# Causal attention of layer 0: one stacked score product, and row sums applied at the end

### What does this kernel compute?

```python
qw = qp[:, :, idx, :].reshape(bsz, H, seq_len, QKD)
kw = kp[:, :, idx, :].reshape(bsz, KV, seq_len, QKD)
bias = r[None, :] / (r[:, None] + 1)
bias = jnp.where(mask, bias, -jnp.inf) / tau
scores = jnp.einsum('bhqd,bhkd->bhqk', qw, kw) * scale + bias
m = jnp.max(scores, axis=-1, keepdims=True)
e = jnp.exp(scores - m)
denom = jnp.sum(e, axis=-1, keepdims=True)
p = jnp.where(denom > 0, e / jnp.where(denom > 0, denom, 1.0), 0.0)
out = jnp.einsum('bhqk,bhkd->bhqd', p, vs)
out = out * v_emb1 + (1.0 - out) * v_emb0
return out @ Wo.T
```

### What was edited?

The 128 partitions now hold three strips of 32 features, the parts of the split product stacked: queries as first, second, first and keys as first, first, second, so that one product gives all three terms. The position bias lies in three further rows (96 to 98), written once into both query and key buffers by twelve transfers. Rounding of the next group's pieces goes from ScalarE to GpSimd, and each piece loads three times. The probabilities stay unnormalised; the row sums of all units are kept, inverted at the end, turned, spread over the eight rows of a head with a product and multiplied with the output.

```diff
-                nc.tensor.matmul(out[:, 0:w], queries, keys[0][:, b * HALF:b * HALF + w], start=True, stop=False)
-                done = nc.tensor.matmul(out[:, 0:w], queries, keys[1][:, b * HALF:b * HALF + w],
-                                        start=False, stop=not diagonal)
+                for m, part in enumerate(keys):
+                    done = nc.tensor.matmul(out[:, 0:w], queries, part[:, b * HALF:b * HALF + w], start=m == 0,
+                                            stop=m == len(keys) - 1 and not diagonal)
...
-            pe.wait_ge(self.scaled, self.UNITS * g + n + 1)
+            pe.wait_ge(self.scaled if self.normalised else self.exped, self.UNITS * g + n + 1)
...
+            to = at if self.normalised else self.UNITS * g + n
             nc.scalar.activation(self.p[:, n % 4, 0:w], scores[:, 0:w], ACT.Exp, bias=self.negmax[:, at:at + 1],
-                                 accum_out=self.rowsum[:, at:at + 1]).then_inc(self.exped, 1)
+                                 accum_out=self.rowsum[:, to:to + 1]).then_inc(self.exped, 1)
...
-            if self.exists(n, last):
+            if self.normalised and self.exists(n, last):
                 pool.wait_ge(self.inverted, self.UNITS * g + n + 1)
...
-            if self.exists(n, last):
+            if self.normalised and self.exists(n, last):
                 dve.wait_ge(self.exped, self.UNITS * g + n + 1)
...
-    ROUND_AT = {13: (0, 1), 14: (2,), 15: (3,), 20: (4,), 22: (5,)}
-    SPLIT_AT = {14: 0, 15: 2, 16: 3, 22: 4, 24: 5}
-    FIRST_KEYS_AT = 14
+    ROUND_AT = {}
+    SPLIT_AT = {13: 0, 14: 1, 15: 2, 17: 3, 20: 4, 22: 5}
+    FIRST_KEYS_AT = None
...
+    def pool_step(self, pool, g, s, last):
+        if last:
+            return
+        if s in self.SPLIT_AT:
+            i = self.SPLIT_AT[s]
+            self.piece_ready(pool, g + 1, i)
+            if g:
+                pool.wait_ge(self.att.scored, 32 * g)
+            first, whole, _ = self.parts(g + 1, i)
+            self.nc.gpsimd.tensor_copy(first[0:3 * self.ROWS], whole).then_inc(self.rounded, 1)
+            pool.wait_ge(self.rounded, 6 * (g + 1) + i + 1)
+            done, count = (self.k_split, g + 2) if i == 1 else (self.split, 5 * (g + 1) + self.split_order(i))
+            self.split_piece(pool, g + 1, i).then_inc(done, 1)
+            pool.wait_ge(done, count)
...
-            sp.wait_ge(irow_ready, 1)
-            for i in range(8):
-                at = 64 * (i % 2) + F
-                sp.dma_start(qs[at:at + 1, i // 2, :], irow[:]).then_inc(i_loaded[i], 16)
+            sp.wait_ge(bias_step, 5)
+            sp.wait_ge(zeroed, 1)
+            for i in range(2):
+                for at, (mine, other) in enumerate(((0, 2), (1, 2), (0, 3))):
+                    row = slice(3 * F + at, 3 * F + at + 1)
+                    sp.dma_start(att.q[i][row, :, :].bitcast(F32),
+                                 oG[0:1, mine:mine + 1, :].to_broadcast([1, 4, T])).then_inc(bias_loaded[i], 16)
+                    sp.dma_start(att.k[i][0][row, :].bitcast(F32), oG[0:1, other, :]).then_inc(bias_loaded[i], 16)
...
-                for i in range(8):
-                    at = 64 * (i % 2)
-                    sp.dma_start(qs[at:at + F, i // 2, :],
-                                 q_rows[:, bass.ds((4 * g + i // 2) * NB, NB), :]).then_inc(q_loaded[i], 16)
+                for h in range(4):
+                    for m in range(3):
+                        sp.dma_start(qs[m * F:(m + 1) * F, h, :],
+                                     q_rows[:, bass.ds((4 * g + h) * NB, NB), :]).then_inc(q_loaded[h], 16)
...
-                for i in range(2):
-                    sp.dma_start(ks[64 * i:64 * i + F, :], k_rows[:, bass.ds(g * NB, NB), :]).then_inc(k_loaded[i], 16)
+                for m in range(3):
+                    sp.dma_start(ks[m * F:(m + 1) * F, :], k_rows[:, bass.ds(g * NB, NB), :]).then_inc(k_loaded, 16)
...
+            pe.wait_ge(inverted, 1)
+            for t in range(NT):
+                last = nc.tensor.transpose(psS[0:H, 0, t // 4, t % 4 * P:(t % 4 + 1) * P],
+                                           sums[:, t, :, :].rearrange("p g h -> p (g h)"), ident[:])
+                if t % 4 == 3:
+                    last.then_inc(sums_ps, 1)
+            pe.wait_ge(ld["l0_heads"], 16)
+            for half in range(NH):
+                pe.wait_ge(sums_sb, half + 1)
+                nc.tensor.matmul(psS[:, 1, half, :], heads[:], sumsT[:, half * HALF:(half + 1) * HALF], start=True,
+                                 stop=True).then_inc(spread_ps, 1)
...
+            dve.wait_ge(spread_ps, NH)
+            nc.vector.tensor_tensor(oT[:], oT[:], psS[:, 1, :, :].rearrange("p b n -> p (b n)"),
+                                    ALU.mult).then_inc(mixed, 1)
```

More of the change, by code:

```diff
@@ L1026, with __init__ @@
     BANKS = 3
-    def __init__(self, s, nc, ident, dv, mask, hooks, groups):
+    def __init__(self, s, nc, ident, dv, mask, hooks, groups, key_parts=2, normalised=True):
         self.nc, self.ident, self.dv, self.mask, self.hooks = nc, ident, dv, mask, hooks
         self.q = [s.sb(f"q_parts{i}", [P, 4, T], F32R) for i in range(2)]
-        self.k = [[s.sb(f"k{i}_part{m}", [P, T], F32R) for m in range(2)] for i in range(2)]
+        self.k = [[s.sb(f"k{i}_part{m}", [P, T], F32R) for m in range(key_parts)] for i in range(2)]
+        self.normalised = normalised
         self.v = s.sb("v_parts", [P, NT, P], F32R)
@@ L1037, in __init__ @@
         self.negmax = s.sb("neg_max", [P, self.UNITS])
-        self.rowsum = s.sb("row_sum", [P, self.UNITS])
+        self.rowsum = s.sb("row_sum", [P, self.UNITS * (1 if normalised else groups)])
         self.rinv = s.sb("row_inverse", [P, self.UNITS])
@@ L1118, in run @@
             step(0, s, False)
-        with engine.Fori(0, groups // 2 - 1) as pair:
-            group(2 * pair, 0, False)
-            group(2 * pair + 1, 1, False)
+        if groups == 4:
+            group(0, 0, False)
+            group(1, 1, False)
+        else:
+            with engine.Fori(0, groups // 2 - 1) as pair:
+                group(2 * pair, 0, False)
+                group(2 * pair + 1, 1, False)
         group(groups - 2, 0, False)
@@ L1798, with piece_ready @@
 class L0Hooks(Splits):
+    ROWS = 32
     def __init__(self, core, s, rows):
-        self.qs = s.sb("q_whole", [P, 4, T])
-        self.ks = s.sb("k_whole", [P, T])
+        self.qs = s.sb("q_whole", [3 * self.ROWS, 4, T])
+        self.ks = s.sb("k_whole", [3 * self.ROWS, T])
         self.oG = s.sb("o_group", [rows, 4, T])
-        self.q_loaded = [s.sem(f"q_loaded{i}") for i in range(8)]
-        self.k_loaded = [s.sem(f"k_loaded{i}") for i in range(2)]
+        self.q_loaded = [s.sem(f"q_loaded{i}") for i in range(4)]
+        self.k_loaded = s.sem("k_loaded")
         self.stored = s.sem("o_stored_plus_one")
-    ROUND_AT = {13: (0, 1), 14: (2,), 15: (3,), 20: (4,), 22: (5,)}
-    SPLIT_AT = {14: 0, 15: 2, 16: 3, 22: 4, 24: 5}
-    FIRST_KEYS_AT = 14
-    def piece_ready(self, act, to, i):
+    ROUND_AT = {}
+    SPLIT_AT = {13: 0, 14: 1, 15: 2, 17: 3, 20: 4, 22: 5}
+    FIRST_KEYS_AT = None
+    def piece_ready(self, engine, to, i):
         if i:
             return
-        for sem in self.k_loaded + self.q_loaded:
-            act.wait_ge(sem, 16 * to + 16)
+        engine.wait_ge(self.k_loaded, 48 * to + 48)
+        for sem in self.q_loaded:
+            engine.wait_ge(sem, 48 * to + 48)
     def parts(self, to, i):
@@ L1823, in parts @@
         if pair is None:
[L1824 to L1827, removed]
+            return self.att.k[self.which(to)][0][:, cols], self.ks[:, cols], 2
+        heads = slice(2 * pair, 2 * pair + 2)
+        return self.att.q[self.which(to)][:, heads, cols], self.qs[:, heads, cols], 1
@@ L1829, in round_piece @@
     def round_piece(self, to, i):
-        first, _, whole = self.parts(to, i)
-        return self.nc.scalar.activation(first, whole, ACT.Copy)
+        first, whole, _ = self.parts(to, i)
+        return self.nc.scalar.activation(first[0:3 * self.ROWS], whole, ACT.Copy)
     def split_piece(self, engine, to, i):
[L1835 to L1838, removed]
@@ L1839, in split_piece @@
-        return e.tensor_tensor(second, whole, first.bitcast(F32), ALU.subtract)
+        first, whole, strip = self.parts(to, i)
+        rows = slice(strip * self.ROWS, (strip + 1) * self.ROWS)
+        e = self.nc.vector if i == 1 and to == 0 else self.nc.gpsimd
+        return e.tensor_tensor(first[rows], whole[rows], first[rows].bitcast(F32), ALU.subtract)
+    def pool_step(self, pool, g, s, last):
[12 more added lines that the diff above has]
+            pool.wait_ge(done, count)
+        if s == 28:
+            pool.wait_ge(self.att.valued, NT * g + 7)
+            self.round_values(g + 1, slice(1, NT))
+        if s == 31:
+            pool.wait_ge(self.att.valued, NT * g + 8)
+            self.round_values(g + 1, slice(0, 1))
@@ L1859, in l0_attention @@
```

(64 more changed lines are left out.)

### What does the profiler show before the change?

One profiled execution on the slowest core, in us unless ns is written; L12 is line 12 of the kernel. 1 busy time (PEld: TensorE's weight loads), 2 busy tenths in 40 slices (PEclk: granted clock), 3 DMA queues, 4 the chain that ended last, 5 costly groups with the idle time before them and its releaser, 6 DMA issues. The chain is left out here.

```text
span 3770.1 us, 55139 instructions
## 1 busy us (share of the span) xinstructions
PE 3251.6 (86%) x16736; PEld 2534.8 (67%) x16736; DVE 2463.5 (65%) x4877; ACT 1971.1 (52%) x3957; POOL 1694.2 (45%) x1293
## 2 busy tenths in 40 slices
PE   5788698479898989988995999788889988998988
PEld 4566576148566666666883899656666666886767
DVE  4687554965577878875557565378778885555554
ACT  3787433333376767764333333277667774334333
POOL 1676221742366667752212544377666762221111
PEclk8899899889899999999998999899999999999989
DMA  2000231333201111103320000110111103332132
GB/s 76 24 31 2 77 110 61 130 103 116 62 22 28 30 30 29 27 4 122 110 80 26 1 1 1 35 33 25 26 29 32 30 7 101 109 103 93 64 98 73
DMA packets 81187, 204.07 MB, mean 54 GB/s; under 512 B 17179, under 2 KB 20379, under 8 KB 80662
## 3 DMA queue, kind: packets, MB, share of 16 engines
q1 hardware_dynamic: 80774, 200.74, 17.1%
q10 hardware_dynamic: 144, 0.07, 0.0%
HBM read 170.86 MB, written 4.69 MB: 47 GB/s over the span
## 5 line engine op out<-in xcount | busy, mean ns | idle before, releaser
L1253 POOL TENSOR_TENSOR probs<-probs,row_inverse 128x640 f32<-128x640 f32 (+7 forms) x640 | 738.9, 1159 | 485.5 <-DVE row_inverse L1279 474.3
L541 PE MATMUL psUp<-xnT_part,weights_part 128*128 128x512 f32 x3456 | 834.8, 391 | 3.3 <-DVE hidden L694 2.5
L541 PEld LDWEIGHTS psUp<-xnT_part,weights_part 128*128 128x128 f32 x3456 | 651.6, 189 | 141.6 <-POOL weights_part L515 3.3
L518 POOL TENSOR_TENSOR weights_part<-weights,weights_part 128x768 fp32r<-128x768 f32 x136 | 250.9, 1848 | 1010.9 <-ACT weights_part L597 1010.9
L1267 DVE TENSOR_REDUCE neg_max<-psS 128x1 f32<-128x640 f32 (+7 forms) x640 | 476.7, 745 | 134.4 <-PE psS L1157 133.8
L1220 ACT ACTIVATE probs<-psS,neg_max 128x640 f32<-128x640 f32 (+7 forms) x640 | 475.5, 743 | 142.5 <-DVE neg_max L1267 124.7
L1294 DVE TENSOR_TENSOR probsT_part<-psT,probsT_part 128x512 fp32r<-128x512 f32 (+1 forms) x960 | 501.9, 550 | 62.6 <-ACT probsT_part L1236 54.1
L1236 ACT ACTIVATE probsT_part<-psT 128x512 fp32r<-128x512 f32 (+1 forms) x960 | 440.7, 491 | 162.3 <-PE psT L1169 154.0
L1190 PE MATMUL psO<-probsT_part,v_parts 128*128 128x512 f32 x1440 | 441.4, 422 | 76.8 <-DVE probsT_part L1294 76.4
L1169 PE MATMUL psT<-ident,probs 128*128 128x128 f32 x2880 | 445.2, 278 | 46.5 <-DVE probsT_part L1294 44.5
L551 PE MATMUL psDown<-hidden_part,weights_part 128*128 128x512 f32 x1728 | 446.5, 395 | 32.7 <-DVE hidden_part L714 32.7
(11 more groups left out here) (315 smaller groups left out, 4842.1 us busy)
## 6 DMA issues: line engine op xcount, KB each, us to landing
gates<-gate_rows SPq DMA_DIRECT2D x136, 512.0 KB, 4.0
weights<-in_l_ffn SPq DMA_DIRECT2D x148, 384.0 KB, 4.4
qk_swapped<-qk_raw SPq DMA_DIRECT2D x384, 64.0 KB, 2.0
bc_broadcast<-bc_rows SPq DMA_DIRECT2D x32, 512.0 KB, 4.4
w_group<-in_l_wgroup SPq DMA_DIRECT2D x16, 384.0 KB, 3.2
q_whole<-q_steps SPq DMA_DIRECT2D x32, 128.0 KB
w_o_group<-in_l_wo SPq DMA_DIRECT2D x16, 256.0 KB, 2.8
rope<-in_l_rope SPq DMA_DIRECT2D x2, 1024.0 KB, 5.3
```

Source lines behind the costliest of these rows:

```text
L518: nc.gpsimd.tensor_tensor(w[1][:, j, :], wt[:, j, :], w[0][:, j, :].bitcast(F32), ALU.subtract).then_inc(w_split, 1)
L541: last = nc.tensor.matmul(psU[:, u % 2, g, :], wp[:, j, g * D + k * P:g * D + (k + 1) * P], xp[:, k, cols(half)], start=n == 0, stop=n == ...
L1253: self.nc.gpsimd.tensor_tensor(self.p[:, n % 4, 0:w], self.p[:, n % 4, 0:w], self.rinv[:, at:at + 1].to_broadcast([P, w]), ALU.mult).then_ ...
```

### How fast was the old version?

| | before |
|---|---|
| time, median of 3 runs | 3769.83 us (3767.76 to 3774.42) |
| span of the profiled execution | 3770.1 us |
| TensorE busy | 3251.6 us (86%) |
| VectorE busy | 2463.5 us (65%) |
| ScalarE busy | 1971.1 us (52%) |
| GpSimd busy | 1694.2 us (45%) |

### What was predicted before the run?

The prediction took four engines tied in a ring, reaching about 85%, to bound the attention's loop. Its terms, -32 in the loop, +12 at the start and +2 at the end, summed to -18: 3752 us, range 3728 to 3772.

### Did it help?

New time over old: 0.9944, so faster.

The changed kernel takes 3749.43 us (median of 4 runs, 3747.37 to 3752.07) against 3770.54 us (median of 4 runs of the kernel before): 21.1 us less, a ratio of 0.9944 with a 95% interval of 0.9932 to 0.9957. The profiled execution has a span of 3750.3 us against 3770.1 us.

The account below looks back on a forecast made before the run.

Parts of the forecast that it names:

- The sum: Whole kernel: -32 us in the attention's loop, +12 at the start, +2 at the end, together -18 us.
- The loop's 32 us: Attention's loop: four groups of about 67 us each fall to 58 to 59 us, 8 saved each, 32 in all.
- The method for the loop: Per group: TensorE keeps about 49 us, ScalarE 51, VectorE 49; at the same 85 to 87% it takes 58 to 59.
- TensorE's term: Attention's loop: dropping the second score product takes some 9 us of TensorE per group rather than 16.
- ScalarE's term: Attention's loop: ScalarE loses the rounding of four query and two key pieces, 5.4 us per group.
- VectorE's term: Attention's loop: VectorE loses 32 reciprocals of 148 ns and one key split, about 6 us per group.
- the scaling's latency would leave the path: Exponential to transpose: GpSimd loses the scaling, over 30 us per group, gains perhaps 10 of rounding; its latency leaves this way.
- The start: Before the loop: 15 first-group loads instead of 10 add 5 to 8 us; bias steps and transfers about 5 more.
- The end: After the loop: transposes and spreading product fit in VectorE's 7.28 us wait; the multiplication adds about 1.5 to 2 us.
- The slower outcome: Score buffers and in-order queues set the pace: a group gains only 3 us, the start costs 15; 3776 us, chance 0.10.
- the ring: Attention's steady stretch: four engines tied together, none saturated alone, so about 85% busy is what they reach.

### Why was the prediction right?

The main cause of the measured 21 us is that the loop became 31.2 us shorter, and nearly all of this is the sum of two things: taking out the second score product is worth 18 to 20 us, and taking the rounding of the next group's pieces off ScalarE 10 to 13 us. The first was measured at three places: 18.1 us (269.05 to 250.95, scaling and rounding as before), 19.5 us (270.25 to 250.75, scaling out) and 19.6 us (257.45 to 237.85, scaling out and rounding on GpSimd). The second was measured at two: 12.8 us with the second product in the loop (270.25 to 257.45) and 12.9 us without it (250.75 to 237.85), both with the scaling out. Some 3 us of each of these two are falls of TensorE's granted clock from 1.00 to 0.50 (from 2.4 to 1.2 GHz) in the kernels that round on ScalarE with the scaling out; in groups that stayed at 1.00 the rounding costs 3.3 to 3.4 us in each of three groups, 10 us, and the product 4.5 to 4.8 us in each of four, 18 to 19 us. Against the loop's gain stand 14.3 us more before the first score product and 0.7 us at the end.

- **The sum.** It was -32 in the loop, +12 at the start and +2 at the end: -18. The trace has -31.2, +14.3 and +0.7: -16.2 for the stage. The measured medians differ by 21.1 us; the rest lies in later stages with unchanged code and is scatter as far as the traces tell. So that the kernel came so close to the forecast is partly luck.
- **The loop's 32 us were counted as four times 8.** Three groups gained 7.7 to 8.2 us, but the fourth, which has no next group to round for, 4.8 us: 28.9 us together. Of the other 2.3 us, 1.7 lie in the loop's tail, where the kernel before ran at a clock of 0.50 from 367 to 370 us and the changed one, after a wait of TensorE as long (1.75 us), stayed at 1.00; no run shows that the change is the reason. This part is luck. (The 67 us for a group before fit the loop from its first score product, 107.3 us; from 102.4 us, as stated, it would be 68.)
- **The method for the loop held, with the engines exchanged.** It took what each engine has left in a group and a share of 85 to 87% for the busiest, and had ScalarE as the busiest with 51 us, TensorE and VectorE with 49. In the second group of the changed kernel VectorE is the busiest with 51.2 us of 57.4 (89%), ScalarE has 49.8 and TensorE 48.2: two sizes were off by 1 to 2 us in opposite directions and the largest stayed the same. Over the whole loop of the seven kernels measured, those of before and after among them, the busiest engine's share is 85.5 to 86.9% in five (after: VectorE 205.34 of 237.85 us, 86.3%); with the second product alone back it is 88.4%, and with scaling and rounding both on GpSimd 78.5%, because there GpSimd's order holds the others up. The share is a summary, not a mechanism: with the second product in, TensorE is the busiest by far (234.79 us against ScalarE's 216.99), and moving the rounding off ScalarE still gave 12.8 us.
- **TensorE's term was sized right**: some 9 us a group, from eight products ending in 1.98 us, not the 16 us that their mean durations add up to. TensorE's busy time fell by 35.5 us, 8.9 a group. Only 18 to 20 us of it came out in time.
- **ScalarE's term was right**: 5.4 us a group of rounding. Three groups carry it within the loop, 16 us; its busy time fell by 17.0 us. At a clock of 1.00 some 10 us of it came out in time, in the tiles where the pieces stood in ScalarE's queue ahead of its next work.
- **VectorE's term was too large.** It was put at 6 us a group, from rows of 148 ns per reciprocal. Busy time fell by 9.7 us in four groups, 2.4 us each. With rounding on ScalarE in both, dropping 128 reciprocals took 7.1 us off (214.92 to 207.79), 56 ns each: the rows of neighbouring instructions overlap (in the kernel before a row maximum runs until 111.42 us and the reciprocal behind it starts at 111.34). And it bought nothing, 0.2 us of loop.
- **That the scaling's latency would leave the path was worth nothing by itself.** With only the scaling out, the loop took 270.25 us against 269.05. It is needed all the same: with the rounding on GpSimd and the scaling put back there, the loop took 271.65 us, 33.8 us more, and the transposes waited 27.8 us for GpSimd, against 3.5 us with the scaling there and the rounding on ScalarE. Taking the scaling off made GpSimd free to take the rounding, which took it 5.4 us a group (16.1 us of casts in three groups) where the forecast had said perhaps 10.
- **The start was a little worse than forecast**, +14.3 against +12. The queue reached the keys' store 8.1 us later (the forecast said about 5), and from the first load to the first rounded piece passed 21.9 us instead of 15.7, 6.2 more (forecast 5 to 8, from half as many transfers again). Of the three microseconds by which the first of these was undersized, 2.4 lie in one of the bias steps on VectorE, told below.
- **The end was cheaper**: transposes and spreading product hid in the wait for the reloaded output, as forecast, and the multiplication took 1.22 us; TensorE's final products then took 5.37 us instead of 5.92.
- **The slower outcome** did not come. It had the two score buffers and the in-order queues of VectorE and ScalarE set the ring, so that a group gains only 3 us; after the change a group takes 57.4 us against 65.6, from the second group's exponentials.

What stays open: why 35.5 us of TensorE's work gave 18 to 20 us, and not more or less, was not taken apart. That the remaining engines then set the pace fits the shares, but no run removed VectorE's or ScalarE's work further, and none changed the number of score buffers. With scaling and rounding both on GpSimd the clock over the loop was 0.92 against 0.98, so part of the 33.8 us may be slower matmuls behind the waits, and another order of GpSimd's work was not tried.

### What carries over to other kernels?

In a loop where four engines work at 70 to 87%, do not look for the one limit: sum what each engine has left, and try the share that the busiest has now; here it stayed at 85 to 88% in six of seven loops, and the seventh, held up by one engine's order, fell to 78.5%. The effect of one removal can be checked by the place in the period where it acts, and is best read where the granted clock is the same in both traces: single falls of the clock moved a group by more than 1 us here. Count in how many periods a removed piece stands; the last group had no rounding to lose. Taking work off an engine that has slack can be worth nothing alone and still be what makes another move possible, so judge such a pair together. Short operations' rows overlap with their neighbours': a row's mean times its count can overstate what its removal gives, and here the removal took 56 ns of the 148 off the engine.

### What was not expected of the hardware?

VectorE's step on one partition with 1024 elements took 3.75 us in the changed kernel and 1.36 us in the one before. The timelines of VectorE and GpSimd of the changed kernel:

```profile
69.44 3.52 POOL L1991 MEMSET q_parts<- 128x4096 f32 x1
...
69.75 3.75 DVE L2078 TENSOR_SCALAR inverse_position<-inverse_position,inverse_tau 1x1024 f32<-1x1024 f32 x1 [1.00 <-DMA inverse_position<-in_l_inverse]
...
72.89 0.86 POOL L1993 MEMSET v_all<- 128x256 f32 x1
```

and of the kernel before:

```profile
68.45 0.96 POOL L1959 MEMSET v_parts<- 128x1024 f32 x1
...
68.59 1.36 DVE L2029 TENSOR_SCALAR inverse_position<-inverse_position,inverse_tau 1x1024 f32<-1x1024 f32 x1 [0.28 <-DMA inverse_position<-in_l_inverse]
```

In both it ends 0.54 us after the end of the memset that ran when it began (73.50 after 72.96; 69.95 after 69.41): it looks as if it stood still for the memset, and GpSimd's next memset of 128x256, 0.31 us before, then took 0.86 us. That is 2.4 us of the later start. The five kernels of the experiments show the same: the step starts 0.11 to 0.41 us after the memset of 128x4096, takes 3.65 to 3.95 us, and ends 0.53 or 0.54 us after it. The kernel with the second product put back has one more memset, for the part of zeros, and there a later cast, which takes 0.68 us in the changed kernel, took 1.05 us and ended 0.54 us after that memset (75.82 after 75.28).

```profile
74.33 0.95 POOL L1998 MEMSET k_zero_part<- 128x1024 f32 x1
...
74.77 1.05 DVE L2085 CAST o_group<-key_position 1x1024 fp32r<-1x1024 f32 x1
```

No run moved the large memset away from the step, so for the 2.4 us this stays a reading. The Trainium skill's page "SBUF — State Buffer", section "Who interferes with whom", describes such a lock: a tensor_scalar or a cast can enter a mode in which it contends with GpSimd for the port pair that the two share, whoever issues first has it for the whole instruction, and "the other **fully blocks** (not throttle)". All seven traces agree, with the 0.53 to 0.54 us above.
